# GpSimd clips the feed-forward activations; TensorE adds the mask to the first masked batch's scores

### What is the reference?

```python
x = x + _L0_xattn_ref(_layernorm(x), ctx_1024, ctx_1024, ...)           # 16 heads of depth 8
x = x + _L0_ffn_ref(_layernorm(x), w1, conv_w, conv_b, w2)
x = x + _L1_xattn_ref(_layernorm(x), ctx_1024, ctx_1024, mask, ...)
x = x + _L1_ffn_ref(_layernorm(x), router_w, fc1_w, fc2_w)              # 8 experts, top 2

# inside _L0_ffn_ref
def act_quant(x):
    scale = 127.0 / jnp.clip(jnp.max(jnp.abs(x), axis=-1, keepdims=True), 1e-05)
    return jnp.clip(jnp.round(x * scale), -128, 127) / scale
# inside _L1_xattn_ref
logits = jnp.einsum('bhqd,bhkd->bhqk', q, k) * scale
logits = logits + mask.astype(logits.dtype) * -1000000000.0
attn = jax.nn.softmax(logits, axis=-1)
```

### What was edited?

`quant_clip` moves from VectorE's stream to GpSimd's, where it stands for batch b ahead of the layer norm of batch b-1. For batch 0 of the masked layer GpSimd writes the query-wise mask, scaled for the matmul, into the third `mask_k` buffer, which is otherwise first used for batch 2; TensorE adds it to the scores with one 512-column matmul per head, and VectorE takes one plain maximum per head. Batches 1 to 7 of the masked layer are as before.

```diff
--- before.py
+++ after.py
@@ -751,6 +751,16 @@
             for j in range(TILES):
                 y_scatter(eng, j)
 
+        def ffn_rows(eng, b):
+            ln_power(eng, ln_f0, b)
+            ln_apply(eng, ln_f0, b, bo[1])
+
+        def quant_clip(eng, b):
+            for i in range(NT):
+                eng.wait_ge(g_round, b * NT + i + 1)
+                eng.wait_ge(gi_ps, b * NT)
+                eng.tensor_scalar(f_int[:, i, :], f_whole[:, i, :], 127.0, -128.0, ALU.min, ALU.max).then_inc(g_int, 1)
+
         def attention_gpsimd(eng, l, part, between={}):
             a = att[l]
             s = (ln_a0, ln_a1)[l]
@@ -762,8 +772,12 @@
                     hold(eng, a.k_in, (b + 3) * DMA)
                     if exists(b):
                         hold(eng, a.s_max, (b + 1) * 16)
-                    eng.tensor_scalar(mask_q[r][:, :, :], mask_in[:, 0, :, :], -MASK_A * MASK_B, 1.0,
-                                      ALU.mult, ALU.mult).then_inc(a.k_q, 1)
+                    if b == -2:
+                        eng.tensor_scalar(mask_k[2][:, :, :], mask_in[:, 0, :, :], MASK_B, 1.0,
+                                          ALU.mult, ALU.mult).then_inc(a.k_q, 1)
+                    else:
+                        eng.tensor_scalar(mask_q[r][:, :, :], mask_in[:, 0, :, :], -MASK_A * MASK_B, 1.0,
+                                          ALU.mult, ALU.mult).then_inc(a.k_q, 1)
                     if exists(b - 1):
                         hold(eng, a.t_ps, b * 16)
                     eng.tensor_scalar(mask_k[(b + 2) % 3][:, :, :], mask_in[:, 1, :, :], MASK_B, 1.0,
@@ -886,8 +900,10 @@
             attention_gpsimd(eng, 0, "tail")
             attention_gpsimd(eng, 1, "head")
             for b in range(NB):
-                ln_power(eng, ln_f0, b)
-                ln_apply(eng, ln_f0, b, bo[1])
+                quant_clip(eng, b)
+                if exists(b - 1):
+                    ffn_rows(eng, b - 1)
+            ffn_rows(eng, NB - 1)
             attention_gpsimd(eng, 1, "main 1")
             moe_gpsimd(eng)
 
@@ -1267,9 +1283,18 @@
                               x_tiles(t), ALU.add).then_inc(a.x_new, 1)
             ln_stats(eng, (ln_a0, ln_a1)[l], t, (a.x_new, t + 1))
 
+        def plain_max(eng, a, t, n):
+
+            eng.wait_ge(a.s_ps, t * 16 + n + 1)
+            eng.tensor_reduce(row_max[:, :, n], ps[:, head_bank(BANKS_S, n)[0], :].rearrange("p (i k) -> p i k", i=NT),
+                              AX.X, ALU.max).then_inc(a.s_max, 1)
+
         def masked_max(eng, t, n):
 
             a = att[1]
+            if t == 0:
+                plain_max(eng, a, t, n)
+                return
             if n == 0:
                 hold(eng, a.k_q, t + 1)
             hold(eng, a.s_ps, t * 16 + n + 1)
@@ -1298,9 +1323,7 @@
                 for n in range(H):
                     if exists(b + 1):
                         if l == 0:
-                            eng.wait_ge(a.s_ps, (b + 1) * 16 + n + 1)
-                            eng.tensor_reduce(row_max[:, :, n], ps[:, head_bank(BANKS_S, n)[0], :].rearrange("p (i k) -> p i k", i=NT),
-                                              AX.X, ALU.max).then_inc(a.s_max, 1)
+                            plain_max(eng, a, b + 1, n)
                         else:
                             masked_max(eng, b + 1, n)
                     if l == 1 and n == 4 and exists(b - 2):
@@ -1496,12 +1519,6 @@
                 eng.reciprocal(fa[:, 1, :], fa[:, 3, :]).then_inc(g_stat, 1)
                 eng.tensor_scalar(fa[:, 2, :], fa[:, 3, :], wq_stat[:, 3:4], None, ALU.mult).then_inc(g_stat, 1)
 
-            def quant_clip(b):
-                for i in range(NT):
-                    eng.wait_ge(g_round, b * NT + i + 1)
-                    eng.wait_ge(gi_ps, b * NT)
-                    eng.tensor_scalar(f_int[:, i, :], f_whole[:, i, :], 127.0, -128.0, ALU.min, ALU.max).then_inc(g_int, 1)
-
             def residual(b):
                 eng.wait_ge(fy_ps, b + 1)
                 eng.wait_ge(fa_kept, b + 1)
@@ -1517,7 +1534,6 @@
                 quant_scale(b)
                 if exists(b + 1):
                     conv_sides(eng, b + 1, 1 - r)
-                quant_clip(b)
                 if exists(b - 1):
                     residual(b - 1)
 
@@ -1530,7 +1546,6 @@
             keep_factors(NB - 2)
             quant_scale(NB - 1)
             low_parts(eng, 1, 1, BANKS_HEAD[1])
-            quant_clip(NB - 1)
             masked_max(eng, 0, 0)
             residual(NB - 2)
             masked_max(eng, 0, 1)
@@ -1633,9 +1648,15 @@
             bank, back = head_bank(BANKS_S, n)
             if n >= back or after(b, 0):
                 eng.wait_ge(a.s_max, b * 16 + n - back + 1)
+            masked = l == 1 and isinstance(b, int) and b == 0
+            if masked:
+                if n == 0:
+                    eng.wait_ge(a.k_q, 1)
+                eng.matmul(ps[:, bank, :], neg_mask_eye[:, :], mask_k[2][:, :, :].rearrange("p i k -> p (i k)"),
+                           start=True, stop=False)
             for i in range(NT):
                 mm = eng.matmul(ps[:, bank, i * S:(i + 1) * S], q_stack[r][:, st, i * P:(i + 1) * P],
-                                k_blocks[r][:, st, j, :], start=True, stop=True)
+                                k_blocks[r][:, st, j, :], start=not masked, stop=not masked or i == NT - 1)
             mm.then_inc(a.s_ps, 1)
 
         def ffn_hidden(eng, b, r, half):
```

### What did one profiled run look like?

The page is one execution under the profiler, slowest core; times in us unless marked ns, Lnnn a source line. Parts: engine busy times, 40 slices in busy tenths (PEclk is TensorE's granted clock), DMA queues, the critical chain, the costliest instruction groups (busy, mean ns, idle before and its releaser), DMA issues.

```text
span 514.6 us, 11513 instructions
## 1 busy us (share of the span) xinstructions
PE 448.6 (87%) x3693; PEld 366.9 (71%) x3693; DVE 355.0 (69%) x1297; ACT 302.4 (59%) x649; POOL 217.9 (42%) x439
## 2 busy tenths in 40 slices
PE   3669999999997879966999999999999799899960
PEld 2467767777775668854777778788777589799960
DVE  6767787878783288878787787877878258444424
ACT  5237777767767468873266666557566545466540
POOL 4660364123316135555101225454453557666650
PEclk9989999999999999977599999999999979999995
DMA  7463324332405994043243334433310301323107
GB/s 216 148 215 100 102 79 132 100 99 76 135 4 226 426 421 171 0 134 97 80 116 126 114 100 138 132 107 113 110 60 3 85 23 32 86 80 86 53 15 245
DMA packets 40699, 61.56 MB, mean 120 GB/s; under 512 B 6121, under 2 KB 30506, under 8 KB 39232
## 3 DMA queue, kind: packets, MB, share of 16 engines
q1 hardware_dynamic: 38080, 56.20, 33.8%
q0 software_dynamic: 2272, 4.24, 2.6%
q10 hardware_dynamic: 288, 0.39, 0.2%
HBM read 31.45 MB, written 29.23 MB: 118 GB/s over the span
## 4 chain that ended last, share of the span: by engine, by line
PE 46%; DVE 12%; issue 5%; ACT 3%; DMA 2%; POOL 1%; DVEq 0%; POOLq 0%; SPq 0%; ACTq 0%
PE ps L1677 6%; PE ps L1868 6%; PE ps L1637 6%; PE ps L1719 6%; PE ps L1879 5%; PE ps L1722 5%; DVE ps L1278 2%; ACT probs L1007 2%; PE ps L1846 1%; DMA k_blocks<-y_dram 1%; DVE fa L1487 1%; PE ps L1933 1%; DVE conv_out L908 1%; PE ps L1620 1%; PE ps L1604 1%
## 5 line engine op out<-in xcount | busy, mean ns | idle before, releaser
L1007 ACT ACTIVATE probs<-ps 128x512 f32<-128x512 f32 x256 | 147.3, 598 | 85.0 <-PE ps L1722 80.7
L1637 PE MATMUL ps<-k_blocks,q_stacks 128*128 128x256 f32 x512 | 123.2, 326 | 12.7 <-DVE row_max L1278 4.5
L1278 DVE CUSTOM_DVE_ANT_0 ps<-ps,mask_q 128x256 f32<-128x256 f32 x256 | 102.6, 450 | 23.5 <-PE ps L1637 21.5
L1722 PE MATMUL ps<-q_stacks,k_blocks 128*128 128x256 f32 x512 | 106.6, 292 | 1.9 <-DMA q_stacks<-maxT 1.8
L1722 PEld LDWEIGHTS ps<-q_stacks,k_blocks 128*128 128x128 f32 x512 | 88.7, 193 | 21.9 <-issue 10.6
L1302 DVE TENSOR_REDUCE row_max<-ps 128x2 f32<-128x512 f32 x128 | 84.5, 686 | 26.6 <-PE ps L1637 25.3
L1637 PEld LDWEIGHTS ps<-k_blocks,q_stacks 128*128 128x128 f32 x512 | 84.4, 205 | 22.1 <-issue 8.7
L1677 PE MATMUL ps<-probs,v_aug 128*32 128x256 f32 x1024 | 69.2, 387 | 4.3 <-ACT probs L1007 3.1
L803 POOL TENSOR_SCALAR max_split<-row_max 128x16 fp32r<-128x16 f32 x32 | 6.6, 206 | 130.5 <-issue 87.0
L1719 PE MATMUL ps<-mask_k,neg_mask_eye 128*128 128x512 f32 x128 | 55.3, 432 | 0.0
L739 POOL DMA_INDIRECT y_dram<-x_ring x39 | 39.7, 1018 | 21.5 <-ACT x_ring L1086 12.7
(11 more groups left out here) (214 smaller groups left out, 748.4 us busy)
## 6 DMA issues: line engine op xcount, KB each, us to landing
slots_dram<-x_ring SPq DMA_DIRECT2D x1, 10400.0 KB, 30.0
q_stacks<-q_dram SPq DMA_DIRECT2D x32, 256.0 KB
k_blocks<-k_dram SPq DMA_DIRECT2D x128, 48.0 KB
q_dram<-qk_parts SPq DMA_DIRECT2D x16, 256.0 KB, 2.9
k_dram<-qk_parts SPq DMA_DIRECT2D x16, 256.0 KB, 2.9
mask_in<-host_mask SPq DMA_DIRECT2D x8, 512.0 KB, 3.6
experts<-host_experts SPq DMA_DIRECT2D x1, 4096.0 KB, 39.0
x_ring<-slots_dram SPq DMA_DIRECT2D x39, 65.0 KB, 2.1
```

Of the source, the lines that this page charges most:

```text
L1007: eng.activation(probs[:, n // HPS % 2, n % HPS, :, :].rearrange("p k q -> p (k q)"), ps[:, head_bank(BANKS_T, n)[0], :], ACT.Exp).then_in ...
L1278: last = eng.tensor_tensor_reduce(out=scored, in0=scored, in1=mask_q[t % 2][:, i, :], scale=1.0, scalar=-3.0e38, op0=ALU.add, op1=ALU.max, ...
L1637: mm = eng.matmul(ps[:, bank, i * S:(i + 1) * S], q_stack[r][:, st, i * P:(i + 1) * P], k_blocks[r][:, st, j, :], start=True, stop=True)
L1722: mm = eng.matmul(ps[:, bank, k * S:(k + 1) * S], k_blocks[r][:, st, j, k * P:(k + 1) * P], q_stack[r][:, st, :], start=(l == 0), stop=(l ...
```

### How fast was the old version?

| | before |
|---|---|
| time, median of 3 | 516.68 us |
| the profiled execution: time, span | 516.38 us, 514.6 us |
| TensorE matmul busy | 448.6 us (87%) |
| VectorE busy | 355.0 us (69%) |
| ScalarE busy | 302.4 us (59%) |
| GpSimd busy | 217.9 us (42%) |
| chain that ended last, by engine | TensorE 46%, VectorE 12%, issue 5%, ScalarE 3% |

### Did it help?

Run time went down by 1.1%.

The changed kernel took 510.02 us (median of 6, 507.80 to 512.45) against 516.70 us (median of 6, 513.01 to 517.97) for the kernel before on the same chip: a ratio of 0.9891, 95% interval 0.9859 to 0.9922, so 1.1% faster. A second set of 6 executions gave 510.59 us and a ratio of 0.9894 (0.9862 to 0.9927). The forecast was 514.2 us with a range from 511.3 to 516.8 us: the direction was right, the size was not.

A forecast was written before the change was run, and what follows sets the result against it. TensorE was taken to bound the feed-forward steps, the TensorE and VectorE loop the last heads. Handover 1.5 us plus the stage before 1 us made 2.5 us off 516.7, about 514.2 us, range 511.3 to 516.8.

The forecast's parts named there:

- Moving the clip would give about 1 us in the steady feed-forward stage: Steady feed-forward stage: 0.94 us per batch leaves VectorE, TensorE leaves about 0.2 us to win, about 1 us over five or six steps.
- GpSimd would take the clip at about 1.3 us per batch and stay within the step: Feed-forward steps: GpSimd, busy 3.27 us of 6, adds two clips at 1.3 us per batch, 4.6 us in all, which fits.
- The handover would give 1.5 us, all of it ahead of the last batch's residual: Feed-forward to masked layer: first maximum about 1.3 us earlier without the clip, shorter next maxima, last residual 1.5 us earlier.
- The last heads, behind that residual, would stay at about 1.0 us each: Last heads of the first masked batch: bound by the TensorE and VectorE loop, about 1.0 us per head as today.
- unless the denser work brings the clock back earlier: Exception for the last heads: they would beat about 1.0 us each if TensorE's clock rose sooner; no size given.
- Everything behind would start earlier and be otherwise unchanged: All stages behind the handover: start earlier by the 2.5 us gained, with no further change.

### Why was the prediction right on the direction and wrong on the size?

The change saved 5 to 7 us (516.7 to 510.0 us, and 515.8 to 510.6 us in a second comparison), where 2.5 us had been forecast. Two stretches gained. One is the handover, from the last scale reduction of the feed-forward stage to the first exponential scores of the masked layer: 3.4 to 4.0 us, because the last clip and the mask addition were off VectorE there. The other is the attention stage behind it, up to its last mask matmul: 1.8 to 2.1 us, because TensorE's clock, which in the kernel before lay at 0.50 (1.2 GHz) from about 238.7 us in one profile and 235.3 us in the other to 255.7 us, was at 1.00 (2.4 GHz) there. The forecast had neither the second half of the first term nor anything of the second.

That the clock by itself is worth time can be seen without any relief of VectorE. With the clip and the maxima left on VectorE, and one overwritten matmul per head of the first masked batch put into TensorE's stream, the kernel took 514.8 us against 516.5 us, a ratio of 0.9958 (0.9938 to 0.9979). With 14 more such matmuls in three waits ahead of the first masked scores it took 514.0 us against 516.2 us, a ratio of 0.9946 (0.9917 to 0.9975).

**Moving the clip would give about 1 us in the steady feed-forward stage: it gave about 0.1 us.** The forecast saw that TensorE was busy 5.77 us of 6.00 and still booked its last 0.2 us per batch. From the first to the seventh batch's scale reduction, at clock 1.00 throughout, four profiles with the clips on VectorE took 37.20 to 37.24 us and four with the clips on GpSimd 37.12 to 37.17. With seven of the eight clips put back on VectorE the kernel was as fast (510.5 us, ratio 0.9890, against 0.9894). So VectorE did not set the step. That TensorE did fits its busy time, but no run shortened its work to test it.

**GpSimd would take the clip at about 1.3 us per batch and stay within the step: right.** It took 1.31 us where VectorE took 0.94. The Trainium skill, page "GPSIMD Engine Reference", section "When to use GPSIMD", says that elementwise work with one input runs at roughly line rate there; the trace agrees only roughly, since GpSimd took 1.4 times as long as VectorE.

**The handover would give 1.5 us, all of it ahead of the last batch's residual: that part was right, and the rest was missing.** Counted from the last scale reduction, the first masked maximum, no longer behind the clip, started 1.3 to 2.1 us earlier, where 1.3 was forecast, and the last residual 1.7 to 2.3 us earlier, where 1.5 was forecast. With the clip alone moved, the residual came 1.5 to 1.6 us earlier.

**The last heads, behind that residual, would stay at about 1.0 us each, since at clock 0.50 the mask matmul costs 0.43 us: wrong, and the first failed step.** They came at 0.76 us each instead of 0.96, and the stretch from the residual to the first exponential scores took 11.1 us instead of 12.9, which is 1.7 to 1.8 us that the sum put at nothing. With the maxima plain and the clip left on VectorE it was 11.1 us as well. With the maxima left masked and the clock brought back to 1.00 by overwritten matmuls it was 13.2 and 13.3 us, in two kernels. So this gain came with the shorter maxima, not with the clock alone. The forecast named a condition ("unless the denser work brings the clock back earlier") and then gave the sum without it; in both profiles of the changed kernel the clock was at 1.00 from 232 us on. Its 0.43 us was right only by luck: the row gives the mean duration of 128 matmuls of which most ran at clock 1.00 (median 398 ns), and at 0.50 the duration was 628 ns, but the matmul behind started 0.43 us later (250.94 to 251.37 us).

The Trainium skill, page "TensorE: Matmul & The Clock Gate", section "Part 1: The HAM clock gate", says that activity releases the throttle; the traces agree. In the kernel before the clock rose at about 255.7 us, after TensorE had worked without a wait since 250.4 us. Ahead of the fall TensorE had been busy 2.92 us of the 6 from 232 to 238 us, in the changed kernel 4.06 and 4.08 of the same 6. The added matmuls were not needed for it: without them, so that the mask was left out of the maximum, the clock was at 0.50 from 240 to 242 us and back at 1.00 from 243 us, and the kernel took 512.1 us (ratio 0.9909, 0.9874 to 0.9944, not told apart from the changed kernel).

**Everything behind would start earlier and be otherwise unchanged: wrong, and the second failed step.** The attention stage, whose instructions the change doesn't touch, fell from 158.6 and 158.7 us to 156.8 and 156.6. In the kernel before the slow clock reached into its first 4.8 us (250.9 to 255.7 us); there TensorE is the bottleneck (142.4 of 144 us busy from 256 to 400 us), so a halved clock should cost up to half of that, 2.4 us by this estimate. The fifth mask matmul of the stage started 6.1 to 6.3 us behind the first before and 4.2 us after, and this difference accounts for the stage's gain. The stage kept its 158.8 us when only the clip was moved and the clock was still low at its start, and fell to 157.0 us when one overwritten matmul per head was added to the kernel before and nothing else changed.

Taken together, handover and attention give 5.4 to 5.9 us, which lies within the measured gain of 5.2 to 6.7 us. The first two profiles differ by more, 8.2 us: 2.0 us ahead of the first reduction and 1.9 us behind the attention stage are the clock of single executions, less 1.4 us in the feed-forward stage for the same reason. In the second profile of the changed kernel the first of these was 0.4 us and the second 0.9.

What stays open: whether the shorter maxima would give their 1.7 us in the handover if the clock stayed at 0.50 there. In every profile with plain maxima the clock was back at 1.00 by 243 us, and no run held it low. What the overwritten matmuls won ahead of the last residual (9.0 us instead of 10.2) is no measure of it, since they kept the clock at 1.00 from 224 to 232 us, where the changed kernel's own was at 0.79 and 0.57.

### What carries over to other kernels?

Where TensorE waits for another engine again and again in a short stretch, read the granted clock there and behind it: relief of the other engine can then be worth more than its own time, by the matmuls that no longer run at half clock, and these may lie in the next stage. Before crediting a moved operation with a gain in each step, add up the step on the engine that is busiest; here seven of eight moves were worth about 0.1 us together and the eighth, at a seam between stages, was worth 2.1 us. A seam can also be improved with matmuls that do nothing. When they start matters: in the profiles that show it, six of them took 2.90 us behind a fall of the clock and 1.64 us ahead of it.

### What did the runs show of the hardware that was not expected?

- Overwritten matmuls made a kernel faster: 16 of them in the first masked batch gave 0.9958 (0.9938 to 0.9979) with no work taken off any engine.
- In the kernel before the clock fell to 0.50 at about 238.7 us and stayed there until 255.7 us, although the longest wait of TensorE between 232 and 250 us was 1.55 us. There was no one long wait, but several short ones; TensorE had been busy half of the time before the fall (2.92 us of the 6 from 232 to 238 us).
- Elsewhere the clock falls in some executions and not in others of the same instructions: 0.72 at 33 to 45 us before, 1.00 there after, and the feed-forward stage started 2.0 us earlier. Over all twelve profiles it started at 183.8 to 184.6 us where the clock there was 0.72, at 183.3 to 183.6 where it was 0.86, and at 182.0 and 182.6 where it was 1.00. Behind the attention stage it is the same: the rest of the span was 105.1 to 106.3 us where the clock was low for about 6.8 us there (nine profiles), 104.2 and 104.7 us where it was low for 3.4 us, and 103.2 us where it did not fall.
- The clip of 128x512 16-bit values took 612 ns on GpSimd and 427 ns on VectorE (medians of 16).
